# Graph layers with edge attention: setup and first pass joined in one stage, run marks made stretch by stretch from keys in DRAM

### Which function is being tuned?

```python
def _gat_conv(x, src, dst, edge_attr, lin_w, att_src, att_dst, att_edge, lin_edge_w, bias):
    xs = (x @ lin_w.T).reshape(N, H, C)
    ...
    alpha = a_src[src] + a_dst[dst] + a_edge
    alpha = jnp.where(alpha > 0, alpha, LRELU_SLOPE * alpha)
    m = jax.ops.segment_max(alpha, dst, num_segments=N)
    alpha = jnp.exp(alpha - m[dst])
    denom = jax.ops.segment_sum(alpha, dst, num_segments=N)
    alpha = alpha / (denom[dst] + 1e-16)
    msg = xs[src] * alpha[..., None]
    out = jax.ops.segment_sum(msg, dst, num_segments=N)
    return out.reshape(N, D) + bias
...
h0 = x @ in_w.T + in_b
h1 = jax.nn.elu(_gat_conv(x, src_f, dst_f, ea_f, lin_w1, ...))
h1 = _layer_norm(h1 + h0, g1, bn1)
h2 = jax.nn.elu(_gat_conv(h1, src_f, dst_f, ea_f, lin_w2, ...))
...
em = jax.nn.relu(layer_norm(concat([x[src], x[dst]]) @ msg_w + msg_b, ...)) * edge_weights
msgs = jax.ops.segment_sum(em, dst, num_segments=num_nodes)
```

### Which lines change?

The four stages and the first pass become one stage without barriers inside; each step waits only for what it uses. The node projection takes three blocks at a time. The x part of the gathered rows is copied from DRAM to DRAM. Slots are held with even ones in the lower and odd ones in the upper half of the partitions. In place of the marks, the destination of each edge ("key"), repeated for 8 heads, is stored in DRAM; each pass loads a stretch's keys and makes the four marks on VectorE (`p == 2`). The chain links between chunks are worked out from the first and last key of each slot, which go out to DRAM and come back on one partition. The second pass, too, starts its gathers without the barrier that stood before them.

```diff
--- before.py
+++ after.py
-def load_weights(K, D):
...
-def place_edges(K, D):
...
-def run_marks(K):
...
-def nodes_in(K, D):
...
+def prepare(K, D, edges):
...
+    last_dst = D["dst"][0:FT * P].rearrange("(t e) -> t e", e=P)[:, P - 1:P]
+    with nc.allow_non_contiguous_dma("one destination of every tile"):
+        load(sp, last_in, T.lasts_i[:, 0:FT // P], last_dst[0:FT // P * P, :].rearrange("(c p) a -> p (c a)", p=P))
+        load(sp, last_in, T.lasts_i[0:FT % P, FT // P:SC], last_dst[FT // P * P:FT, :])
+    load_x(K, D, K.by_dst[:, :, 0:F], x_in)
+    for a, flat in enumerate((D["src"], D["dst"], D["edge_weight"].bitcast(i32))):
+        load(sp, rows_in, edge_rows[0:TILES - 1, a, :], flat[0:full].rearrange("(t e) -> t e", e=P))
+        load(sp, rows_in, edge_rows[TILES - 1:TILES, a, 0:E - full], flat[full:E].rearrange("(t e) -> t e", t=1))
...
+    attention_weights(first_in, 1)
...
+    load(act, sent, K.rows1[0:N, 0:F], D["x"])
...
+    first_in.after(dve, pe)
+    fold_attention(K, T, fold, 0, T.W1)
+    last_in.after(dve)
+    filled.after(dve)
+    blocks_of_slots(K, T, place)
+    place.after(pool, sp)
+    rows_in.after(pool, act)
...
+    for c in range(SC):
+        erows.done(pool.indirect_dma_start(out=T.erow_flat[:, c, :], out_offset=None,
+                                           in_=edge_rows.rearrange("t a e -> t (a e)"),
+                                           in_offset=bass.IndirectOffsetOnAxis(ap=T.tile_i[:, c:c + 1], axis=0)))
...
+    evacuated, copied, squared, multiplied = node_rows(K, T, sent, h0_out)
+    evacuated.after(pe, pool)
+    copied.after(pe)
+    squared.after(pool)
+    copied_a.done(pool.tensor_copy(K.a_node[:, :, 0:H], T.stage[:, :, F:F + H]))
+    erows.after(act, dve, pe)
+    multiplied.after(act)
+    srcs.done(act.activation(T.srcf, T.erow[:, :, 0, :].bitcast(i32), ACT.Copy))
+    turned = K.relay("slots_turned")
+    srcs.after(pe)
+    slot_columns(K, turned, srcs, K.SRC, T.srcf, dve, 0)
+    place.done(act.activation(T.dstf, T.erow[:, :, 1, :].bitcast(i32), ACT.Copy))
+    copied_a.after(pool)
+    srcs.after(pool, dve)
+    sent.after(pool)
...
+    place.after(sp, act)
+    full_c, pairs_left, singles = SLOTS // P, (NW - 1) * WS % P // 2, SLOTS - (NW - 1) * WS
+    with nc.allow_non_contiguous_dma("both ends of every slot, once"):
+        for e in range(2):
+            load(sp, ends_out, key_ends[e].rearrange("c (p a) -> p c a", a=1), T.dstf[:, :, e * (P - 1):e * (P - 1) + 1])
+    for c0, c1 in ((0, 1), (1, full_c)):
+        for k in range(2):
+            chunks = K.keys[k, c0 * HALF * H * P:c1 * HALF * H * P].rearrange("(c m h e) -> m c h e", m=HALF, h=H, e=P)
+            lanes = T.dstf[k * HALF:(k + 1) * HALF, c0:c1, :]
+            for c in range(c1 - c0):
+                load(sp, keys_out if c0 else keys_first, chunks[:, c, :, :], lanes[:, c, :].unsqueeze(1).broadcast_to([HALF, H, P]))
...
+    ends_out.after(sp)
+    h0_out.after(sp)
+    first_of, last_of = (key_ends[e].rearrange("c (k m) -> c k m", k=2) for e in range(2))
+    chunks = (NW - 1) * CH
...
+    block_back.after(dve)
+    block_words(K, T, words, slot_words, pair_words)
+    rest_in.after(dve, pe)
+    cleared.after(dve)
+    place.after(pe)
+    fold_rest(K, T, fold)
+    ends_in.after(dve)
+    h0_out.after(dve)
+    wts.after(dve)
+    chunk_links(K, T, links_out)
...
+def node_rows(K, T, sent, h0_out):
...
+    for g, blocks in enumerate(groups):
+        if g + 1 < len(groups):
+            turn(g + 1)
...
+        for b in blocks:
+            squared.step(act, lambda: act.activation(T.squares, K.by_dst[:, b, 0:F], ACT.Square,
+                                                     accum_out=T.stage[:, b, F + H:F + H + 1]))
+        squared.step(act, lambda: act.activation(K.by_dst[:, b0:b0 + n, F + H:F + H + 1], T.stage[:, b0:b0 + n, F + H:F + H + 1],
+                                                 ACT.Copy))
...
+        if g % 4 == 3 or g == len(groups) - 1:
+            a, z = groups[g // 4 * 4][0], blocks[-1] + 1
+            evacuated.after(sp)
+            squared.after(sp)
+            load(sp, sent, rows(K.rows1)[:, a:z, F:], T.stage[:, a:z, :])
...
-            sp.dma_start(E.marks[:, b, :, 0:w], K.marks[z, :, :, 0:w]).then_inc(E.loaded[b], 16)
+            size, kz = CH * H * P, slots_each(z)
+            if E.first and z == 0:
+                E.keys_first.after(sp)
+            if E.first and z == 2:
+                E.keys_rest.after(sp)
+            keys = K.keys[0:kz, z * size:(z + 1) * size].rearrange("k (p e) -> p k e", e=P)
+            after = K.keys[0, z * size + H * P:(z + 1) * size + H * P].rearrange("(p e) -> p e", e=P)
+            sp.dma_start(E.kt[:, b, 0:w].rearrange("p (k e) -> p k e", e=P), keys).then_inc(E.loaded[b], 16)
+            with K.nc.allow_non_contiguous_dma("first key of the next chunk"):
+                sp.dma_start(E.kt[:, b, w:w + 1], after[:, 0:1]).then_inc(E.loaded[b], 16)
...
-    starts, in_first, in_last, ends = (E.marks[:, b, k, 0:w] for k in range(4))
+    starts, in_first, in_last, ends = (E.marks[:, k, 0:w] for k in range(4))
+    if p == 2:
+        keys = E.kt[:, b, 0:w]
+        E.wait_marks(dve, z)
+        at_least(dve, E.topped, z)
+        dve.tensor_tensor(ends, keys, E.kt[:, b, 1:w + 1], ALU.not_equal).then_inc(E.marked, 1)
+        dve.tensor_scalar(in_first, keys, keys[:, 0:1], -BIG, ALU.not_equal, ALU.mult).then_inc(E.marked, 1)
+        dve.tensor_scalar(in_last, keys, keys[:, w - 1:w], -BIG, ALU.not_equal, ALU.mult).then_inc(E.marked, 1)
+        dve.wait_ge(E.marked, 4 * z + 1)
+        dve.tensor_scalar(starts[:, 1:w], ends[:, 0:w - 1], -BIG, None, ALU.mult).then_inc(E.marked, 1)
     if p == 3:
-        E.wait_marks(dve, z)
+        dve.wait_ge(E.marked, 4 * z + 4)
...
-def edge_pass(K, layer):
-    E = Pass(K, layer)
-    dve, pool = K.dve, K.pool
-    dve.memset(E.acc, 0.0)
-    narrow = K.relay(f"iota_narrow{layer}")
-    narrow.step(pool, lambda: pool.iota(E.iota_bf, [[0, P]], base=0, channel_multiplier=1, allow_small_or_imprecise_dtypes=True))
-    narrow.step(K.pe, lambda: K.pe.transpose(E.iota, E.iota_bf, K.ident_bf[:, :]))
-    pool.memset(E.zero, 0.0)
-    pool.memset(E.minus_one, -1.0)
-    pool.memset(E.rhs[:, :, :, AW - 1:AW], 1.0)
+def clear_first(E):
+    K, E.cleared = E.K, E.K.relay(f"edge{2 - E.first}_cleared")
+    E.cleared.done(K.dve.memset(E.acc, 0.0))
+    E.cleared.done(K.dve.memset(E.zero, 0.0))
+    E.cleared.done(K.dve.memset(E.minus_one, -1.0))
+    E.cleared.done(K.dve.memset(E.marks, 0.0))
+    E.iota_made = K.relay(f"edge{2 - E.first}_iota")
+    E.iota_made.done(K.pool.iota(E.iota_bf, [[0, P]], base=0, channel_multiplier=1, allow_small_or_imprecise_dtypes=True))
+def edge_pass(E):
+    K = E.K
+    edge_rows_in(E)
+    E.cleared.done(K.dve.memset(E.rhs[:, :, :, AW - 1:AW], 1.0))
     if E.first:
-        pool.memset(E.feat, 0.0)
-    K.barrier()
-    edge_rows_in(E)
+        E.cleared.done(K.dve.memset(E.feat, 0.0))
+    E.iota_made.step(K.pe, lambda: K.pe.transpose(E.iota, E.iota_bf, K.ident_bf[:, :]))
+    E.iota_made.after(K.dve)
+    E.cleared.after(K.dve, K.pe, K.act)
     edge_side_loads(E)
     edge_pe(E)
     edge_act(E)
     edge_dve(E)
+def first_pass(K, D):
+    E = Pass(K, 1)
+    clear_first(E)
+    prepare(K, D, E)
+    edge_pass(E)
+def second_pass(K):
+    E = Pass(K, 2)
+    clear_first(E)
+    edge_pass(E)
...
-        run(load_weights, D)
-        run(place_edges, D)
-        run(run_marks)
-        run(nodes_in, D)
-        for layer in (1, 2):
-            run(edge_pass, layer)
-            run(attention_out, layer, D)
+        constants(K)
+        run(first_pass, D)
+        run(attention_out, 1, D)
+        run(second_pass)
+        run(attention_out, 2, D)
         run(jump)
         run(message_pass)
         run(update, D, out)
```

More of the change, by code:

```diff
@@ new lines, in constants, with load, column, row_of @@
+    K.rows2 = K.dram("rows2", [NPAD, ROW2])
+def load(queue, relay, dst, src):
+    relay.done(queue.dma_start(dst, src))
+def column(vector):
+    return vector.rearrange("(a f) -> a f", f=1)
+def row_of(vector):
+    return vector.rearrange("(a f) -> a f", a=1)
+class Setup:
+    def __init__(self, K, edges):
+        R = K.arena
+        at = NB * DCOL1
+        self.stage = R[:, at:at + NB * (ROW1 - F)].rearrange("p (b w) -> p b w", b=NB)
+        at += NB * (ROW1 - F)
+        self.h0 = table(R, F, at)
+        self.ends = R[0:1, at:at + 5 * 832].rearrange("a (k q) -> a k q", k=5)
+        at += NB * F
+        SW = SC * P
+        lanes = lambda a: R[:, a:a + SW].rearrange("p (c e) -> p c e", e=P)
+        self.srcf = self.local = lanes(at)
+        self.valid = lanes(at + SW)
+        self.WT = R[:, at + SW:at + SW + SLOTS]
+        w = R[:, at + 2 * SW:at + 2 * SW + 1100]
+        self.att = w[:, 0:6 * H].rearrange("p (m h) -> p m h", h=H)
+        self.lin = w[:, 64:64 + 2 * F].rearrange("p (m f) -> p m f", f=F)
```

(201 more changed lines are left out.)

454 lines of the change are left out of this document (138 added, 316 removed).

### What does the profiler show before the change?

The page is one execution under the profiler, slowest core; times in us unless marked ns, Lnnn a source line. Parts: engine busy times, 40 slices in busy tenths (PEclk is TensorE's granted clock), DMA queues, the critical chain, the costliest instruction groups (busy, mean ns, idle before and its releaser), DMA issues. The chain is left out here.

```text
span 7311.2 us, 144110 instructions
## 1 busy us (share of the span) xinstructions
PE 5297.5 (72%) x35458; PEld 4600.8 (63%) x35458; DVE 4833.5 (66%) x15093; ACT 2953.1 (40%) x10064; POOL 4832.2 (66%) x4955
## 2 busy tenths in 40 slices
PE   2278888888888258998888988734777777777762
PEld 1166677667776247887877877633666666666651
DVE  3567777777777745556555555556777777777766
ACT  1234444444444212222222222232666666666652
POOL 0077777777777257777777777423777777777764
PEclk9679998999889556667666666666999889999986
DMA  2544444444444122222222222212222222222230
GB/s 41 155 117 120 119 120 121 119 120 119 120 119 119 40 78 67 65 67 67 65 67 66 67 65 67 66 39 72 80 80 80 80 80 81 80 80 80 80 83 18
DMA packets 345532, 615.92 MB, mean 84 GB/s; under 512 B 88263, under 2 KB 218200, under 8 KB 344777
## 3 DMA queue, kind: packets, MB, share of 16 engines
q0 software_dynamic: 208064, 494.30, 25.3%
q1 hardware_dynamic: 114586, 98.26, 4.7%
q10 hardware_dynamic: 22128, 14.14, 0.7%
HBM read 557.81 MB, written 50.96 MB: 83 GB/s over the span
## 5 line engine op out<-in xcount | busy, mean ns | idle before, releaser
L876 POOL DMA_INDIRECT arena<-rows,slot_src x3232 | 3077.5, 952 | 1000.1 <-issue 956.5
L666 POOL DMA_INDIRECT arena<-msg_rows,slot_src x1624 | 1535.4, 945 | 533.9 <-issue 494.4
L1549 PE MATMUL psum<-arena 128*128 x3248 | 805.5, 333 | 495.8 <-DMA arena<-msg_rows,slot_src 482.6
L1054 ACT ACTIVATE arena<-psum 128x512 f32<-128x512 bf16 x808 | 481.8, 596 | 1538.2 <-PE psum L908 1526.6
L948 PE MATMUL psum<-arena 128*128 128x145 f32 x3232 | 952.9, 385 | 0.0
L1195 DVE TENSOR_TENSOR arena<-arena,psum 128x290 f32 x1616 | 731.3, 453 | 317.2 <-DVE arena L1195 309.1
L1549 PEld LDWEIGHTS psum<-arena 128*128 128x128 f32 x3248 | 543.9, 210 | 563.1 <-issue 562.4
L963 PE MATMUL psum<-arena 128*128 x3232 | 677.9, 342 | 290.8 <-DVE arena L1175 239.9
L950 PE MATMUL psum<-arena 128*128 128x145 f32 x3232 | 875.1, 361 | 0.0
L1288 DVE TENSOR_TENSOR arena<-arena,psum 128x129 f32 x1616 | 468.9, 290 | 540.2 <-PE psum L1612 463.9
L963 PE MATMUL psum<-a_src_a_dst,arena 128*128 x3232 | 636.4, 315 | 200.5 <-DVE arena L1175 157.5
(11 more groups left out here) (291 smaller groups left out, 9547.0 us busy)
## 6 DMA issues: line engine op xcount, KB each, us to landing
arena<-rows,slot_src POOLq DMA_INDIRECT x3232, 2.5
arena<-msg_rows,slot_src POOLq DMA_INDIRECT x1624
arena<-run_marks SPq DMA_DIRECT2D x100, 256.0 KB
run_marks<-arena SPq DMA_DIRECT2D x2, 3264.0 KB, 21.3
run_marks<-arena ACTq DMA_DIRECT2D x2, 3264.0 KB, 19.5
rows<-arena ACTq DMA_DIRECT2D x1, 6492.5 KB
edge_alpha<-arena SPq DMA_DIRECT2D x50, 128.0 KB
arena<-edge_alpha SPq DMA_DIRECT2D x50, 128.0 KB
```

The costliest lines, as they stand in the source:

```text
L666: pool.indirect_dma_start(out=self.buffer[:, v % U, j, :], out_offset=None, in_=self.source, in_offset=bass.IndirectOffsetOnAxis(ap=K.SRC[ ...
L876: pool.indirect_dma_start(out=E.rowbuf[:, r, j, :], out_offset=None, in_=E.source, in_offset=bass.IndirectOffsetOnAxis(ap=K.SRC[:, at:at + ...
L1549: pe.matmul(psH[b][:, j, :], onehotT[:, b, j, :], K.by_dst[:, bass.ds(blocks(v, j), 1), :].rearrange("p b w -> p (b w)"), start=True, stop ...
```

### What were the times without the change?

| | before |
|---|---|
| time, median of 3 | 7310.42 us (7308.73 to 7312.9) |
| profiled execution | 7313.02 us, span 7311.2 us |
| busy share of the span | PE 72%, DVE 66%, POOL 66%, ACT 40% |
| gathers of the two passes (L876) | 3,232, 3077.5 us busy, 1000.1 us idle before them |
| gathers of the message pass (L666) | 1,624, 1535.4 us busy, 533.9 us idle before them |
| store of the run marks | 4 transfers of 3264.0 KB |
| loads of the run marks | 100 transfers of 256.0 KB |

### What was expected?

GpSimd's gathers were taken to bound both edge passes and keep their pace. First use near 160 us instead of 358 saved about 200 us, the second pass's start 8 more: 7,100 us predicted, range 7,045 to 7,175.

### Faster or slower?

Change in run time: -2.5%.

The changed kernel takes 7125.61 us (median of 8, 7122.58 to 7132.83) against 7311.37 us (median of 8, 7308.17 to 7315.98): ratio 0.9747, 95% interval 0.9736 to 0.9758, 186 us faster. 7,100 us with a range of 7,045 to 7,175 had been predicted.

The account below looks back on a forecast made before the run.

Parts of the forecast that it names:

- GpSimd sets the pass: Both edge passes: 1,616 gathers each follow one another at about 1.25 us, 0.95 busy and 0.30 issue.
- 1.7 had been allowed: Edge passes: four added VectorE operations per eight visits cost 1.7 us in 40, where VectorE idles about 10.
- The strongest way to lose: Edge passes: bursts of marks hold GpSimd up 3 us in each of 100 stretches, giving 7,400 us; slower 0.04.
- The gain lies ahead of the first gather: Setup, 353 us before the first gather: about 100 us run marks, another 100 node projection, a barrier after each stage.
- running the stages side by side wins it: Setup: with projection and edge placement side by side, first rows are used about 200 us earlier.
- one longest chain of overlapping steps: Setup: weights and x 30 us, slot blocks 8, thirteen gathers 18, then projection to 70, casts 95, keys 135, links.
- First use near 160 us: Start of the first pass: first gathered rows used near 160 us instead of 358, about 200 us gained.
- The projection: Setup: node projection, run beside the edge-row gathers, lasts until about 70 us.
- the casts and transposes behind it: Setup, after the node projection: casts and transposes run to about 95 us.
- the way of the slot ends to DRAM and back: Setup: keys and slot ends out and back behind some 6.7 MB of key stores, from about 95 to 135 us.
- The links, the last wait and the way to the first use: End of setup: chunk links 13 us and a last wait, from about 135 us to first use near 160.
- the second pass's start: Between the passes: second-pass gathers start without waiting for clears and a barrier, 8 us more gained.

### Why was the prediction right?

**The main cause.** The time fell from 7311.37 to 7125.61 us because the first gathered row of the first pass is used at 193.0 us instead of 359.0, and everything behind it moves along: GpSimd's gathers set both passes and kept their pace (1.257 against 1.254 us each in the first pass, 2,034 us for the second in both kernels). In the two profiled executions, 180.0 us apart, that is 166.0 us; 12.7 more come from five visits gathered before the pass can start, 6.9 from the second pass's earlier start, and the rest went 5.6 us the other way. What shortened the setup was measured in parts. With the stages put apart again by barriers, each with its own loads, the changed kernel took 7200.82 us instead of 7125.61, so overlap is worth 75 us. The larger part, some 110 us, came from stages that are shorter in themselves, the start of the second pass among them. The marks' part alone, put into the kernel before, took 7281.06 us instead of 7310.48: 29 us. Two waits taken out of the old edge placement took 7290.98 us instead of 7311.88: 21 us. These are 125 of 186 us, measured on different kernels, so they need not add up exactly. The other 60 or so no run took apart; the trace of the kernel with its stages apart places some 36 of them, with the weights' stage 17.0 us shorter than before, the node projection's 11.1 and the start of the pass 7.9. Which edit did it there, such as the projection three blocks at a time, half of the row store made early or the clears moved ahead, stays open.

**GpSimd sets the pass: right.** It was read from gathers that follow one another with hardly more than 0.30 us of issue between them. With the four marks of every stretch made twice, some 140 us more work for VectorE, the kernel took 7128.08 us against 7125.61: no difference. The marks measured 0.42, 0.41, 0.35 and 0.25 us in the first pass, 1.43 us per stretch, where 1.7 had been allowed. The strongest way to lose, a burst of marks that holds up the five buffered visits, did not happen. The Trainium skill, "Perfetto Trace Analysis", section "Identifying the Most-Contended Engine", goes by occupancy for VectorE, ScalarE and GpSimd and takes the engine with the highest. Among these three that would have been VectorE in the first pass (1,558 us busy of 2,006) and not GpSimd (1,520), whose issue time is not counted as busy; the doubled marks decide against VectorE. TensorE's matmuls were busy for 1,681 us of the same stretch, and no run changed its load; that it is not the limit either is read from the gathers, of whose 435.9 us of idle time, in 1,800 us of the kernel with the marks twice, 412.2 are issue, 20.7 are put down to ScalarE, 3.0 to VectorE and none to TensorE.

**The gain lies ahead of the first gather, and running the stages side by side wins it: right in the first, partly in the second.** The prediction drew the gain from one longest chain of overlapping steps and did not divide it. Overlap was 75 of the 186 us; nearly all the rest came from shorter stages. The stage of the run marks, 103 us long before, gave up only 29 us when the marks alone left it, as its transposes, its chain links and a store of 6.7 MB of keys stayed. The Trainium skill, "Perfetto Trace Analysis", section "Optimization Strategy", says that a kernel whose stages are bound by different engines may gain from interleaving them. The run with the stages apart agrees in direction, with the 75 us above.

**First use near 160 us: missed by 33 us.** This is the step that failed, though the range held the time. Two terms were too small. The projection was to end near 70 us and the casts and transposes behind it near 95; they ended at 96.4 and 111.9. By the trace ScalarE began its part of the projection only at 62.8 us, all its idle time before put down to issue, and TensorE waited 40.8 us for it; one of the transfers that ScalarE issued, a store of 11 KB of padding rows behind the copy of x, stands there with 34.7 us. No run took that wait away. And the way of the slot ends to DRAM and back was put at 40 us and took 61.6 (111.9 to 173.6), as they were read back on the same queue behind 28 key stores that took 53.6 us to issue. With the ends read back ahead of the key stores, VectorE's wait fell from 49.8 to 16.4 us, the first use came at 160.5 us, and the kernel took 7095.0 us instead of 7125.61. The links, the last wait and the way to the first use took 19.5 us, where 25 had been put.

**One gain was left out of the sum.** Beside the second pass's start the prediction counted only the earlier first use. Five visits, 20 of the pass's 1,616 gathers, were done by 131.8 us, before the rest of the setup had ended, and the first of them were used up at 3.7 us a visit, faster than the 5.0 us that GpSimd takes to gather one: 12.7 us. By luck this made up for part of the missed 33. **The second pass, which gathers without waiting for clears and a barrier, was to start 8 us sooner: 6.9 were measured.**

### What carries over to other kernels?

When one engine paces a long stage, ask what its first useful instruction waits for, and follow that chain through every queue: work off that chain, such as the marks made twice here, cost nothing that shows, and of time saved on it most came through to the end: 30.6 of 32.5 us with the read-back moved ahead, 20.9 of 26.3 with two waits less, 29.4 of 40.9 with the marks' part alone. A short read-back that everything waits for belongs ahead of bulk stores in its queue; here that order alone was worth 31 us. In a setup of several stages that is bound by waits, expect gains from both sides, the overlap of the stages (75 us here) and shorter stages (some 110 us), and then look for the transfer that still stands at the end.

### What did the runs show of the hardware that was not expected?

The two stores of the slots' first and last keys, 6.5 KB each in pieces of 4 bytes, landed 15.5 us after their issue, with the DMA engines busy nearly all the while. Windows of the kernel after and, below, of the one with the ends read back first, where no key store runs yet; a share over 1 means that spans overlap:

```profile
113.00:121.00 8.00, 2.59 (x14) 2.33 (x14) 5.63 (x21) 0.70 (x3) 6.44 (x6) 0.50 1.40 31
121.00:129.00 8.00, 0.22 (x2) 0.11 (x1) 2.60 (x13) 0.00 (x0) 6.17 (x7) 0.50 1.06 39
...
131.00:136.00 5.00, 0.00 (x0) 0.00 (x0) 0.00 (x0) 0.00 (x0) 0.77 (x1) 0.50 1.02 358
```

```profile
113.00:121.00 8.00, 2.81 (x14) 2.45 (x14) 5.59 (x26) 0.00 (x0) 6.19 (x6) 0.50 1.22 34
```

At 31 to 39 GB/s the engines were as busy as at 358 GB/s a few microseconds later. The Trainium skill, "DMA: Bandwidth & Descriptors", section "Specifications", asks for 512 bytes and more per piece for full rate and says that smaller ones are read, modified and written. The rate here agrees in direction; that they are read, modified and written no run shows, and gathers of 1,060-byte rows ran beside the stores.

In the kernel after, between 103 and 125 us, single gathers took GpSimd up to 1.78 us to put out, against 0.95 us otherwise. Crowded DMA engines alone don't explain it: the five gathers issued from 116.6 to 121.6 us kept 0.94 to 0.95 us, in a stretch with a DMA share of 1.46:

```profile
116.50:122.80 6.30, 2.81 (x14) 2.44 (x14) 3.93 (x19) 0.00 (x0) 4.73 (x5) 0.50 1.46 32
```

The five gathers from 107.4 to 116.3 us that took 1.20 to 1.78 us ran beside VectorE's longer operations that read and write SBUF alone, the memory that all engines share (L385 to L387 and L542 to L546, 107.0 to 115.5 us), and the two beside its casts out of PSUM, TensorE's output memory (104.5 to 107.0 us) kept 0.95. So VectorE may be what held GpSimd up; no run took those operations away.

For ScalarE, issuing a store of 11 KB of padding rows took 34.7 us in the kernel after, behind a copy of 3,125 KB, and 27.6 us with the stages apart, behind the same copy; no run took that wait away.
